# A fused attention and feed-forward layer on 8 cores: value products two slots behind the scores, and the sums and shift of the second norm on other engines

## The diff under test

Scores and values: TensorE holds two score slots instead of one before it makes the value products of the older one, and VectorE's merges follow in the same order; the slots M and OT no longer empty the queue. Second norm: GpSimd does the running sums and their casts, and issues its first feed-forward weight loads among them; VectorE keeps the residual and the normalisation, and in the second half it leaves the scale and shift to ScalarE, 16 instructions placed behind the gelu of unit 0. TensorE makes the second half's sum matmuls behind unit 0 instead of unit 1, waits for the first half by its own count, and takes up the second half feature tile by feature tile.

```diff
@@ -17,6 +18,7 @@
 BIG = 1.0e9
 EPS = 1e-5
 NP_RING = 5
+LAG = 2
 NE = 22
 
 
@@ -500,6 +502,34 @@
         for dc in range(16):
             e.dma_start(out=wo_sb[:, dc], in_=wo[dc]).then_inc(S[f"wo_{dc}"], 16)
 
+        def gather(i):
+            hf, dc = i // 16, i % 16
+            e.wait_ge(S["x2_rdy"], i + 1)
+            t = x2[:, dc, hf * 512:(hf + 1) * 512]
+            if dc == 0:
+                if hf > 0:
+                    e.wait_ge(S["accb"], 2 * hf)
+                e.tensor_copy(acc1, t).then_inc(S["acc1u"], 1)
+                return
+            e.wait_ge(S["acc1u"], i)
+            e.tensor_tensor(acc1, acc1, t, ALU.add).then_inc(S["acc1u"], 1)
+            e.wait_ge(S["sq2"], i + 1)
+            if i >= 2:
+                e.wait_ge(S["acc2u"], 15 * hf + dc - 1)
+            e.tensor_tensor(acc2, acc2, sq2[:, i % 2, :], ALU.add).then_inc(S["acc2u"], 1)
+
+        def gather_out(hf):
+            e.wait_ge(S["acc1u"], 16 * (hf + 1))
+            if hf > 0:
+                e.wait_ge(S["st2_ps"], hf)
+            e.tensor_copy(accb[:, 0, :], acc1).then_inc(S["accb"], 1)
+            e.wait_ge(S["acc2u"], 15 * (hf + 1))
+            e.tensor_copy(accb[:, 1, :], acc2).then_inc(S["accb"], 1)
+
+        for i in range(16):
+            gather(i)
+        gather_out(0)
+
         def u_load(hc):
             if hc >= 4:
                 if UIDX[(hc - 4, 1)] + 1 > 0:
@@ -516,9 +546,15 @@
                 e.wait_ge(S["wo_ps"], NWO)
             e.dma_start(out=wl_sb[:, i % 4], in_=wl[i // 16, i % 16]).then_inc(S[f"wl_{i % 4}"], 16)
 
+        for i in range(16, 32):
+            gather(i)
+            if i in (19, 21, 23, 25):
+                u_load((i - 19) // 2)
+        gather_out(1)
         for g in range(4):
             for hl in range(16):
-                u_load(16 * g + hl)
+                if 16 * g + hl >= 4:
+                    u_load(16 * g + hl)
             for dc in range(16):
                 l_load(16 * g + dc)
 
@@ -708,7 +744,7 @@
         e.wait_ge(S["mod_ev"], 8)
         for s in PRE:
             slot_mms(s)
-        pend = None
+        held = collections.deque()
         for h in range(16):
             e.wait_ge(S["rope"], 6 * (h + 1))
             e.wait_ge(S["t_done"], h + 1)
@@ -719,13 +755,11 @@
                 while u < s.f1:
                     u += proj(STAGE_WINS[h][u // 32], u % 32)
                 if s.kind in ("S", "W"):
-                    if pend is not None:
-                        pv(pend)
-                    pend = s
-                elif pend is not None and s.kind in ("M", "OT"):
-                    pv(pend)
-                    pend = None
-        pv(pend)
+                    held.append(s)
+                if len(held) > LAG:
+                    pv(held.popleft())
+        while held:
+            pv(held.popleft())
 
         wob = [0, 1, 4, 5]
 
@@ -752,7 +786,9 @@
             wo_mm(i, 15)
 
         def stats2(hf):
-            e.wait_ge(S["accb"], hf + 1)
+            e.wait_ge(S["accb"], 2 * hf + 2)
+            if hf > 0:
+                e.wait_ge(S["var2"], hf)
             e.matmul(pb[6][:], ones[:], accb[:, 0, :], start=True, stop=True)
             e.matmul(pb[7][:], ones[:], accb[:, 1, :], start=True, stop=True).then_inc(S["st2_ps"], 1)
 
@@ -771,6 +807,8 @@
             for pr in range(2):
                 bank = pb[2 * (u % 2) + pr]
                 for dc in range(16):
+                    if u == 4 and pr == 0:
+                        e.wait_ge(S["h2_b"], dc + 1)
                     mm = e.matmul(bank[:], wu_sb[:, hc % 4, pr, dc, :], h2[:, dc, hf * 512:(hf + 1) * 512],
                                   start=(dc == 0), stop=(dc == 15))
             mm.then_inc(S["up_ps"], 1)
@@ -792,18 +830,13 @@
                               start=(hl == 0), stop=(hl == 15))
             mm.then_inc(S["dn_ps"], 1)
 
-        e.wait_ge(S["x2_rdy"], NWO)
-        e.wait_ge(S["h2_half"], 1)
+        e.wait_ge(S["x2_rdy"], NWO - 2)
+        e.wait_ge(S["h2_a"], 16)
         for g in range(4):
             for u in range(32 * g, 32 * g + 32):
+                up(u)
                 if u == 0:
-                    up(0)
-                    up(1)
                     stats2(1)
-                elif u > 1:
-                    if u == 4:
-                        e.wait_ge(S["h2_half"], 2)
-                    up(u)
             for i in range(32 * g, 32 * g + 32):
                 down(i)
 
@@ -908,7 +941,7 @@
             e.wait_ge(S["x2_rdy"], i + 1)
             if i % 16 == 0:
                 if hf > 0:
-                    e.wait_ge(S["accb"], hf)
+                    e.wait_ge(S["accb"], 2 * hf)
                 dst = acc2
             else:
                 if 15 * hf + dc - 2 > 0:
@@ -927,9 +960,18 @@
         ln2_mid(0)
         for i in range(18, 32):
             square2(i)
-        e.wait_ge(S["up_ps"], 1)
         ln2_mid(1)
+
+        def shift2(dc):
+            e.wait_ge(S["h2_n"], dc + 1)
+            t = h2[:, dc, 512:1024]
+            e.activation(t, t, AF.Identity, bias=modv[:, 48 + dc:49 + dc], scale=onepc[:, 16 + dc:17 + dc]
+                         ).then_inc(S["h2_b"], 1)
+
         for u in range(128):
+            if u == 1:
+                for dc in range(16):
+                    shift2(dc)
             e.wait_ge(S["up_ps"], u + 1)
             if u - 1 > 0:
                 e.wait_ge(S["act_rdy"], u - 1)
@@ -1138,16 +1180,15 @@
                     rope(wi)
                 todo = [wi for wi in s.done if WINS[wi][0] != "V"]
                 if s.kind in ("S", "W"):
-                    if pend is not None:
-                        for j in MERGE_AFTER.get(pend.e, []):
-                            merge(pend.h, j, pend.e)
-                    pend = s
-                elif pend is not None and s.kind in ("M", "OT"):
-                    for j in MERGE_AFTER.get(pend.e, []):
-                        merge(pend.h, j, pend.e)
-                    pend = None
-        for j in MERGE_AFTER[pend.e]:
-            merge(pend.h, j, pend.e)
+                    held.append(s)
+                if len(held) > LAG:
+                    t = held.popleft()
+                    for j in MERGE_AFTER.get(t.e, []):
+                        merge(t.h, j, t.e)
+        while held:
+            t = held.popleft()
+            for j in MERGE_AFTER.get(t.e, []):
+                merge(t.h, j, t.e)
 
         cw(e)
         for c0 in (32, 80):
@@ -1171,30 +1212,13 @@
                 e.wait_ge(S[f"xo_{dc}"], 16)
             e.wait_ge(S["wo_ps"], i + 1)
             t = x2[:, dc, hf * 512:(hf + 1) * 512]
-            ci(e.scalar_tensor_tensor(t, pb[[0, 1, 4, 5][i % 4]][:], modv[:, 32 + dc:33 + dc], t,
-                                      ALU.mult, ALU.add))
-            e.engine_nop().then_inc(S["x2_rdy"], 1)
-            cw(e)
-            if dc == 0:
-                if hf:
-                    if hf > 0:
-                        e.wait_ge(S["accb"], hf)
-                ci(e.tensor_copy(acc1, t))
-            else:
-                ci(e.tensor_tensor(acc1, acc1, t, ALU.add))
-                e.wait_ge(S["sq2"], i + 1)
-                cw(e)
-                ci(e.tensor_tensor(acc2, acc2, sq2[:, i % 2, :], ALU.add))
-                e.engine_nop().then_inc(S["acc2u"], 1)
-
-        def acc_out(hf):
-            cw(e)
-            ci(e.tensor_copy(accb[:, 0, :], acc1))
-            ci(e.tensor_copy(accb[:, 1, :], acc2))
-            e.engine_nop().then_inc(S["accb"], 1)
+            e.scalar_tensor_tensor(t, pb[[0, 1, 4, 5][i % 4]][:], modv[:, 32 + dc:33 + dc], t,
+                                   ALU.mult, ALU.add).then_inc(S["x2_rdy"], 1)
 
         def moments2(hf):
             e.wait_ge(S["st2_ps"], hf + 1)
+            if hf == 1:
+                e.wait_ge(S["h2_a"], 16)
             ci(e.tensor_scalar(mrep2, pb[6][:], 1.0 / D, None, ALU.mult))
             cw(e)
             ci(e.tensor_tensor(lnr2, mrep2, mrep2, ALU.mult))
@@ -1206,30 +1230,31 @@
             t = h2[:, dc, hf * 512:(hf + 1) * 512]
             ci(e.tensor_tensor(t, x2[:, dc, hf * 512:(hf + 1) * 512], mrep2, ALU.subtract))
             cw(e)
-            ci(e.tensor_tensor(t, t, rstd2, ALU.mult))
-            cw(e)
-            ci(e.tensor_scalar(t, t, onepc[:, 16 + dc:17 + dc], modv[:, 48 + dc:49 + dc], ALU.mult, ALU.add))
+            if hf == 0:
+                ci(e.tensor_tensor(t, t, rstd2, ALU.mult))
+                cw(e)
+                e.tensor_scalar(t, t, onepc[:, 16 + dc:17 + dc], modv[:, 48 + dc:49 + dc], ALU.mult, ALU.add
+                                ).then_inc(S["h2_a"], 1)
+            else:
+                e.tensor_tensor(t, t, rstd2, ALU.mult).then_inc(S["h2_n"], 1)
 
         for i in range(16):
             residual(i)
-        acc_out(0)
+        done = 0
         for i in range(16, 32):
             residual(i)
             if i == 17:
                 moments2(0)
                 e.wait_ge(S["rstd2"], 1)
-            if i >= 18:
```

(15 more changed lines are left out.)

## What the kernel has to compute

```python
mod = (_silu(c) @ wmod).reshape(4, 6, 1, -1)      # sa, ca, ga, sb, cb, gb
h = _layernorm(x) * (1 + ca) + sa
x = x + ga * attention(h, Wq, Wk, Wv, Wg, Wo)     # 16 heads of 128
h = _layernorm(x) * (1 + cb) + sb
x = x + gb * ((gelu(h @ w_gating[0]) * (h @ w_gating[1])) @ w_linear)   # hidden 8192
# attention, per head:
k_cmp, v_cmp = k.reshape(b, nb, 64, H, HD).mean(2), v.reshape(b, nb, 64, H, HD).mean(2)
p_cmp = softmax(where(cmp_mask, q @ k_cmp * scale, -1e30))
sel = top_k(p_cmp + 2 * one_hot(own block), 8)
p_slc = softmax(where(selected blocks & causal, q @ k * scale, -1e30))
p_swa = softmax(where(causal & (i - j <= 64), q @ k * scale, -1e30))
o = o_cmp * g_cmp + o_slc * g_slc + o_swa * g_swa # gates: sigmoid(h @ Wg)
```

## The kernel as it stood

| | before |
|---|---|
| median of 3 runs | 2742.33 us |
| the profiled execution, its time / its span | 2740.4 us / 2738.8 us |
| TensorE busy over the span | 2436.0 us (89%) |
| VectorE, ScalarE, GpSimd busy | 852.7 us, 583.4 us, 183.6 us |
| TensorE busy and granted clock, 720 to 880 us (heads) | 143.16 of 160 us, 0.95 |
| TensorE busy and granted clock, 1280 to 1320 us (output projection) | 39.79 of 40 us, 1.00 |
| TensorE busy and granted clock, 1360 to 1400 us (turn to the feed-forward) | 16.71 of 40 us, 0.71 |
| the same, 1400 to 1440 us | 19.41 of 40 us, 0.69 |
| TensorE busy and granted clock, 1480 to 1600 us (feed-forward) | 119.42 of 120 us, 1.00 |
| output projection: busy time of its matmuls, of which 501 of 512 are on record | 110.2 us |
| feed-forward, first product: 4014 matmuls on record | 885.0 us |
| GpSimd instructions besides DMA issues in the costliest groups | none |

### Its profile

One profiled execution on the slowest core, in us unless ns is written; L12 is line 12 of the kernel. 1 busy time (PEld: TensorE's weight loads), 2 busy tenths in 40 slices (PEclk: granted clock), 3 DMA queues, 4 the chain that ended last, 5 costly groups with the idle time before them and its releaser, 6 DMA issues.

```text
span 2738.8 us, 37220 instructions; the slowest of 8 cores (2728.4 to 2738.8 us)
## 1 busy us (share of the span) xinstructions
PE 2436.0 (89%) x13714; PEld 1271.2 (46%) x13956; DVE 852.7 (31%) x2072; ACT 583.4 (21%) x939; POOL 183.6 (7%) x349
## 2 busy tenths in 40 slices
PE   4366998888989999879749999999999999999999
PEld 1124555555556555544324444444444444444444
DVE  2426444444444444446840112111121101211112
ACT  2023444444444444432100000000000000000000
POOL 1100000001010100010000000000010000000000
PEclk8568999999999999989979999999999999999999
DMA  9962533334260605275305434544255451544435
GB/s 211 161 154 59 90 44 66 62 55 73 37 101 9 101 14 95 40 152 126 62 0 93 77 54 77 100 77 81 46 83 99 77 92 31 95 87 75 82 82 134
DMA packets 58639, 223.04 MB, mean 81 GB/s; under 512 B 7264, under 2 KB 7776, under 8 KB 47200
## 3 DMA queue, kind: packets, MB, share of 16 engines
q0 software_dynamic: 49680, 184.77, 40.5%
q1 hardware_dynamic: 8784, 35.88, 3.8%
HBM read 396.98 MB, written 8.39 MB: 148 GB/s over the span
## 4 chain that ended last, share of the span: by engine, by line
PE 77%; DVE 9%; DMA 7%; issue 4%; ACT 1%; POOL 1%; DVEq 0%; SPq 0%; ACTq 0%; POOLq 0%
PE pb L774 32%; PE pb L791 16%; PE pb L569 8%; PE pb L562 7%; DMA ARENA<-wmod 5%; PE pb L739 3%; PE pb L629 2%; PE pb L694 2%; DMA ARENA<-xw 2%; PE pb L627 2%; PE pb L664 2%; DVE ARENA L1095 1%; DVE ARENA L1097 1%; DVE ARENA L1207 1%; DVE ARENA L963 1%
## 5 line engine op out<-in xcount | busy, mean ns | idle before, releaser
L774 PE MATMUL pb<-ARENA 128*128 128x512 bf16 x4014 | 885.0, 380 | 54.4 <-DVE ARENA L1249 31.6
L774 PEld LDWEIGHTS pb<-ARENA 128*128 128x128 bf16 x4096 | 401.6, 98 | 537.3 <-issue 56.9
L791 PE MATMUL pb<-ARENA 128*128 128x512 bf16 x2007 | 440.5, 379 | 2.2
L569 PE MATMUL pb<-ARENA 128*128 128x512 bf16 x1482 | 380.1, 394 | 15.8 <-DVE ARENA L971 10.3
L1249 DVE TENSOR_TENSOR ARENA<-ARENA,pb 128x512 bf16<-128x512 bf16 x128 | 87.9, 688 | 789.2 <-ACT ARENA L936 789.0
L936 ACT ACTIVATE ARENA<-pb 128x512 bf16<-128x512 f32 x128 | 76.4, 598 | 1154.6 <-PE pb L774 1154.6
L791 PEld LDWEIGHTS pb<-ARENA 128*128 128x128 bf16 x2048 | 200.4, 98 | 241.6
L880 ACT ACTIVATE ARENA<-pb 128x512 bf16<-128x512 f32 x352 | 209.7, 598 | 407.2 <-PE pb L629 299.8
L562 PE MATMUL pb<-ARENA 128*128 128x256 bf16 x2048 | 247.1, 273 | 0.0
L569 PEld LDWEIGHTS pb<-ARENA 128*128 128x128 bf16 x1536 | 151.2, 102 | 180.0 <-issue 41.6
L562 PEld LDWEIGHTS pb<-ARENA 128*128 128x128 bf16 x2048 | 197.6, 98 | 39.2
(11 more groups left out here) (115 smaller groups left out, 1579.3 us busy)
## 6 DMA issues: line engine op xcount, KB each, us to landing
ARENA<-wu POOLq DMA_DIRECT2D x64, 1024.0 KB, 8.3
ARENA<-wmod POOLq DMA_DIRECT2D x128, 256.0 KB, 13.8
ARENA<-wl POOLq DMA_DIRECT2D x64, 512.0 KB, 6.4
ARENA<-wmod POOLq DMA_DIRECT2D x32, 512.0 KB, 22.0
ARENA<-xw SPq DMA_DIRECT2D x16, 1024.0 KB, 16.2
ARENA<-wk POOLq DMA_DIRECT2D x16, 512.0 KB, 20.3
ARENA<-wq POOLq DMA_DIRECT2D x16, 512.0 KB, 6.5
ARENA<-wv POOLq DMA_DIRECT2D x8, 1024.0 KB, 10.6
```

Source lines behind the costliest of these rows:

```text
L569: mm = e.matmul(pjb(wi)[:], wqk_sb[:, (2 * h + (kind == "Q")) % 3, dc, :], hT[:, dc, w * 512:(w + 1) * 512], start=(dc == 0), stop=(dc == 15))
L774: mm = e.matmul(bank[:], wu_sb[:, hc % 4, pr, dc, :], h2[:, dc, hf * 512:(hf + 1) * 512], start=(dc == 0), stop=(dc == 15))
L791: mm = e.matmul(pb[4 + i % 4][:], wl_sb[:, l % 4, hl, :], act[:, hl, hf * 512:(hf + 1) * 512], start=(hl == 0), stop=(hl == 15))
```

## Timing with the edit

The kernel now needs 3.2% less time.

The kernel after takes 2657.45 us (median) against 2743.27 us in the same comparison: ratio 0.9683, 95% interval 0.9665 to 0.97, some 87 us less. In single executions of most kernels here the cores of one die ran at a lower granted clock and the time was longer by some per cent; the ratios leave these out, and the medians don't, but for the kernel with one slot held, where two of four runs were of that kind and the other two are given. The profiled execution has a span of 2654.0 us against 2738.8.

The account below looks back on a forecast made before the run. The prediction took the kernel to be bound by TensorE, so its idling where the change acts counts. From 2742 us it took 55 for the heads and 31 for the turn, giving 2656 us, range 2632 to 2688.

Parts of the forecast that it names:

- The heads: Attention heads: TensorE's waits of 61.4 and 19.8 us shrink to about 26 us, saving 55 us.
- these bank waits: Heads: merges still free the banks the next local slot opens, so about 26 us of new or remaining waits stay.
- the clock for the turn alone: Turn to the feed-forward: a few more matmuls at the full clock, counted as within the error.
- the masks would pull ahead of the merges: Heads: with two slots held, masks stand ahead of VectorE's two merges of about 2 us each.
- The turn to the feed-forward: Between output projection and feed-forward: TensorE's waits of 18.6 and 31.6 us shrink, saving 31 us.
- The wait of 18.6 us before unit 0: Turn, first half's normalisation and sums: nearly vanishes, as VectorE loses two additions of 0.69 us per tile.
- The second wait: Turn, second half's normalisation: 31.6 us shrinks to about 18, with unit 2 still waiting for VectorE to finish.
- GpSimd was forecast to keep up: Output projection, 3.5 us per tile: GpSimd's additions stay under 1.75 us, 2.5 times VectorE's 0.69, barely.

## Afterwards

### Why the total was right, and two of its terms were not

The measured outcome is 87 us faster (ratio 0.9683), and its main cause is the order on VectorE in the heads. Before, two sums, three instructions of 0.42 us on a projection's output and two merges of about 2 us each stood ahead of the mask of the next local slot, and TensorE waited up to 4.2 us per head for it. Shorter waits gave about 39 us, and some 25 to 30 us came because TensorE no longer falls to half its clock in nearly every head. With the heads' part alone the kernel took 2674.4 us, 67 us less; with the second norm's part alone 2719.6 us, 22 us less.

**The heads were forecast at minus 55 us, all of it waiting; they gave 64 to 67 us, and the reason was only in part the one named.** Waiting was expected to fall from 81.2 to 26 us and fell to 42.4. The merges come later too, and they free the banks that the next local slot opens, so TensorE now stops 38 times for up to 2.0 us for the merge's last step. The prediction named these bank waits and sized them 16 us too small. What its sum for the heads left out was the clock; it named the clock for the turn alone. In the kernel before, TensorE came back from its 4 us wait at half its clock (granted clock 0.50 in 740 to 742 us), and after the change it seldom does: 0.96 became 1.00 over 400 to 1120 us. Two traces have every matmul on record from the first value product to the projection. With the second norm's part alone, and the heads as before, TensorE was busy for 859.0 us and idle for 99.4; with the heads' part alone, for 827.2 and 64.7. The first holds 11 matmuls more, at most 2.4 us, so about 29 us are shorter matmuls and 35 us less idle time. In the kernel before itself, where 88 matmuls are not on record, it was busy for 844.6 us, so there the matmuls gave at least 17 us; the 65.5 us by which that stretch is longer than with the heads' part alone, less 39.9 us of waits in the heads, leave about 25. Two runs moved the waits and the clock on purpose. Taking 1.4 us of VectorE sums per head out of the kernel before saved 42 us, of which 24.9 were idle time and 15.5 shorter matmuls. Making those sums three times over in the kernel after cost 51 us; against the kernel with the heads' part alone, 29.7 were idle time and 21.5 longer matmuls.

**That the masks would pull ahead of the merges held, and the emptying of the queue was the larger part.** The prediction put the new order down to two held score slots. With only one held, but the queue no longer emptied at M and OT, the kernel took 2689.6 us, 51 of the 67 us; the second slot brought the rest.

**The turn to the feed-forward was forecast at minus 31 us and gave 22.** The wait of 18.6 us before unit 0 was to vanish nearly, as VectorE lost two additions of 0.69 us per tile. It fell to 11.6 us. The failed step is to price VectorE's instructions at what they took before, while GpSimd now works beside them: the multiply took 1.14 us on average instead of 0.43 and the scale 1.02 instead of 0.41, each ending just behind a GpSimd addition. VectorE needed 3.94 us per tile, and 5.59 where two feature tiles came in one turn, while TensorE needs 3.5, and fell behind. With GpSimd's second-half additions cut to 16 columns both went back to 0.43 and 0.41 us, the wait was gone and the kernel took 2638.7 us, 16 us under the kernel after: 11.6 of wait, 3 of the first 31 matmuls at the half clock, and 1.5 of a wait inside the projection.

The Trainium skill's page "SBUF — State Buffer", section "Who interferes with whom", says that GpSimd shares VectorE's second pair of ports, that a VectorE instruction with two SBUF inputs or in a 2-port mode contends with a GpSimd instruction that reads SBUF, and that the first to start blocks the other fully. The trace agrees: the multiply that came second took 1.30 us, ending 0.27 us after the addition; the subtraction of the mean, which comes first, kept its 0.68 us, and the addition that began 0.29 us into it took 1.52 us instead of 1.27.

**The second wait, forecast to shrink from 31.6 us to about 18, came to 16.2.** Its parts were right: sums behind unit 0, then 16 pairs of subtract and multiply, 1.13 us apart, and unit 2 still waits for the end of them.

**GpSimd was forecast to keep up, at under 1.75 us per addition.** It took 1.38 and 1.36 us, 2.0 times VectorE's 0.69. That held; the cost lay on the neighbour.

So that 2656 us lies within 2 us of the measured 2657 is luck, two misses that cancel: the heads gave 9 to 12 us more than forecast, and the turn 9 us less. Within the heads, too, 16 us less waiting than forecast and the clock's 25 to 30 us, which had no term, partly cancel.

### What to carry to other kernels

When a wait repeats, look at the granted clock in windows of a few microseconds behind it: here a 4 us wait per head cost nearly 2 us more per head in slower matmuls (25 to 30 us over 16 heads), and that part came back as the wait got shorter. A queue of held work that is emptied at a special slot loses its distance just there, so check the order on the other engines at that slot first. Work moved to GpSimd must be priced twice, for its own time and for what VectorE's two-input and bf16 instructions take beside it.

### What the runs showed of the hardware

- The longer TensorE's wait in a head, the more often it fell to the half clock during the wait or right behind it. The table has, for the profiled core, the longest wait for VectorE of each head from 350 to 1120 us, where it is over 1.5 us, and the granted clock in windows of 2 us beside it:

| kernel | these waits | of them with a window under 0.65 | granted clock, 400 to 1120 us |
|---|---|---|---|
| before | 3.7 to 4.1 us | 13 of 13 | 0.96 |
| sums three times over | 3.0 to 3.3 us | 9 of 12 | 0.97 |
| before, without the sums | 2.6 to 3.0 us | 8 of 13 | 0.98 |
| one slot held | 1.9 to 2.3 us | 3 of 12 | 0.99 |
| after | 1.5 to 2.0 us | 2 of 14 | 1.00 |

- A wait of the same 2.65 us in the kernel without the sums was followed by full clock at 476.54 us and by 0.50 at 659.56 us, so the length alone doesn't decide. The sum of the waits in the heads falls in the same order (81, 75, 64, 51 and 42 us), and no run here separates the two.
- A GpSimd addition of 128x512 f32 took 1.27 us when nothing of VectorE ran in its way and 1.52 us when it began 0.29 us into VectorE's subtraction.
- A bf16 tensor multiply of VectorE went from 0.43 to 1.30 us, and a scale and shift from 0.41 to 1.17 us, behind a running GpSimd addition.
